# Halving ScalarE's pair units once on GpSimd instead of twice, with the vector engine summing 512 columns, and reading biases back ahead of a weight load

## The chip, the cores and the metric

The kernel runs on one core of a Trainium2 chip. The metric is the device time of one launch in microseconds (us). A separate profiled execution gives the trace from which all rows below are read; its engines are TensorE (PE, with its weight loads as PEld), the vector engine (DVE), ScalarE (ACT), GpSimd (POOL) and the queue of SyncE (SP), which issues nearly all DMAs.

## The reference, cut to what matters

The input `x` is 32 batches of 32 rows of 256 values. A conditioning block forms, for all pairs of rows of a batch, a rectified sum and adds it up over the second row; then comes a feed-forward block with ternary weights (256 to 1024 to 256), and `x` is added at the end.

```
a = x @ Wa.T ;  bpart = x @ Wb.T ;  c = relu(cond @ W3.T + b3) @ Wc.T + b1
pair = relu(a[:, :, None, :] + bpart[:, None, :, :] + c[:, None, None, :])
y = relu(sum(pair, axis=2) @ W2.T + b2)
h = layer_norm(gelu(silu(bitlinear(y, w1, b1))))
out = x + bitlinear(h, w2, b2)
```

`bitlinear` scales each row by its root mean square, rounds it to integers of -128 to 127 and multiplies it by weights rounded to -1, 0 and 1. The sum of rectified pairs is computed as half the linear sum plus half the sum of magnitudes, since relu(z) = (z + |z|) / 2.

## The kernel before, in words

The 1024 rows are cut into 8 tiles (t = 0 to 7) of 128 rows, that is four batches. A tile has 8 pair units (u = 0 to 7): one batch times one half of the 256 columns. For a unit, TensorE writes 128 columns x 1024 pair values into one of two PSUM buffers (`pair`, line 377); the buffer of unit k is written again by unit k + 2, once its reader is done. Six of the eight units are read by DVE, which sums magnitudes straight out of PSUM (`magnitudes`, line 857). Units 2 and 5 (`ACT_UNITS`) are read by ACT, which writes 1024 magnitudes to SBUF (`zabs`, line 701). POOL adds the two halves of each group of 32 (`half`, 512 columns, line 1131), waits for that, adds halves again (`fold`, 256 columns, line 1135), and DVE sums the remaining groups of 8 (line 865).

All engines run one list of instructions each, written out by hand over t and u; semaphores join them. At step (t, u) the engines work on several tiles at once: the pairs of tile t, the y projection of tile t-1, the first feed-forward matmuls and silu of t-2, layer norm and the second quantisation of t-3, the output of t-4, and the splitting of a and bpart of tile t+2 into three bf16 parts. The order of DVE in a tile is: u=0 the magnitudes (line 857), then scales of tile t-4 (line 892 waits for a root that POOL computes, line 1102) and the output of t-5 (line 933); u=1 magnitudes; u=2 a maximum; u=3 magnitudes, then another scale that waits for a root of POOL; u=4 magnitudes and silu (line 915); u=5 scales and a maximum; u=6 magnitudes and the sum of POOL's first unit; u=7 magnitudes, the sum of POOL's second unit, the split's subtraction (`rest`, line 881) and the pair sum (`sT`, line 874). The sum of POOL's unit is placed between two magnitudes, and everything after it on DVE stands behind it.

POOL's order in a tile is: u=0 `gain`, u=2 a root, `offset` and the fold of unit 2, u=5 the fold of unit 5, four small splits and a root, u=6 the root that DVE's line 892 wants at the next tile's u=0, u=7 the last part of the split (`parts`, line 1094), after which SP stores the parts to DRAM and loads them back rearranged (`stat`).

PE's order holds, after the pairs of u=1, the transposes of q1 and `project_y` (line 404), which needs `sT` and, at the first tile, the biases read back into `biasp`; it needs the magnitudes of u=1 done before it writes the pairs of u=3, and those of u=4 before the pairs of u=6.

At the start, biases `fb1` and `b2` are split into bf16 parts, stored to DRAM (lines 255 and 256) and read back three times into the rows of `biasp` (line 281). On SP, the load of the second weight `f2` (1 MB, line 278) stands ahead of these three reads; both stand behind the load of `stat` for tile 1 (lines 230 and 233). ACT is the first to use `f2` (line 803, at t=1, u=2).

Of the kernel before, what the change touches and what calls it, by code (L numbers as in the profile page):

```python
# [23 lines left out]
P = 128  # L24
ALU = mybir.AluOpType
ACT = mybir.ActivationFunctionType
AX = mybir.AxisListType.X
# [18 lines left out]
def build(nc, x, cond, W1, b1, W2, b2, W3, b3, f1, fb1, lng, lnb, f2, fb2, cst32, cst16, cstb, out):  # L46
    B, S, V = x.shape
# [13 lines left out]
    with ExitStack() as ctx:  # L61
        def sb(name, shape, dt=F32):
            return ctx.enter_context(nc.sbuf_tensor(name, shape, dt))
# [16 lines left out]
        f2raw = sb("f2raw", [P, VC, INNER])  # L80
# [44 lines left out]
        stat = sb("stat", [KROWS, DEEP, BT, NH, NH, V], BF16)  # L125
        sabs = sb("sabs", [P, 2, VC, P])
        zabs = sb("zabs", [P, 2, 1024])
        half = sb("half", [P, S, S // 2])
        fold = sb("fold", [P, 2, S, S // 4])
        sT = sb("sT", [P, 2, VC, P])  # L130
        yr = sb("yr", [P, 2, V])
        q1 = sb("q1", [P, 2, V], FP16)
# [20 lines left out]
        def col(name, t):  # L153
# [9 lines left out]
            "mid_sb lo_sb stat_in0 stat_in1 spill0 spill1 z_ps sabs_sb zabs_sb zsum_sb lin_ps sT_sb y_ps yr_sb "  # L163
            "ysq_sb yvar_sb rr1_sb q1_sb q1T_ps q1T_sb h_ps tanh_sb silu_sb gelu_sb ymax_sb top1_sb inv1_sb "
            "c1_sb undeq1_sb nmax_sb top2_sb inv2_sb c2_sb negmu_sb hsq_sb hvar_sb rstd_sb nmurs_sb half_sb "
            "fold_sb hn_sb hw_sb n_sb nsq_sb nvar_sb rr2_sb q2_sb q2_last_sb q2T_first_ps q2T_first_sb q2T_ps q2T_sb o_ps xres_in0 "
            "xres_in1 xb_sb o_sb o_out0 o_out1 b0_ps hi0_sb rest0_sb mid0_sb lo0_sb bias_out bias_back ones_sb spill_b0 stat_b0 stat_a0").split()}

        spill = (sm["spill0"], sm["spill1"])
# [36 lines left out]
        def has(t):  # L206
            return 0 <= t < TILES
# [3 lines left out]
        def _(sp):  # L211
            def load_x(t):

                if t >= 2:
                    sp.wait_ge(sm["xT_ps"], t - 1)
                sp.dma_start(xrow[:, t % 2, :], x_rows[t * P:(t + 1) * P, :].rearrange("(h r) v -> r h v", r=HB)).then_inc(x_in[t % 2], 16)

            def shuffle(t):


                sp.wait_ge(sm["lo_sb"], t + 1)
                if t >= 2:
                    sp.wait_ge(stat_in[t % 2], 16 * STAT_DMAS * turn(t - 2))
                sp.dma_start(scratch[t % 2].rearrange("a k p v -> p (a k) v"),
                             parts[:, t % 2, :, :, :].rearrange("p a k v -> p (a k) v")).then_inc(spill[t % 2], 16)
                sp.wait_ge(spill[t % 2], 16 * turn(t))
                if t >= DEEP:
                    sp.wait_ge(sm["lin_ps"], t - DEEP + 1)
                halves = KROWS // 2
                sp.dma_start(stat[0:halves, t % DEEP, :, :, :, :].rearrange("p b h o v -> p (b h) o v"),  # L230
                             scratch[t % 2, 0].rearrange("k (r c) v -> (k r) c v", r=HB).unsqueeze(2).broadcast_to([halves, BT * NH, NH, V]))\
                  .then_inc(stat_in[t % 2], 16)
                sp.dma_start(stat[halves:KROWS, t % DEEP, :, :, :, :].rearrange("p b o h v -> p b o (h v)"),
                             scratch[t % 2, 1].rearrange("k (r b h) v -> (k r) b (h v)", r=HB, b=BT).unsqueeze(2)
                             .broadcast_to([halves, BT, NH, NH * V])).then_inc(stat_in[t % 2], 16)
# [22 lines left out]
            def load_residual(g):  # L258

                rows = x_rows[g * GROUP * P:(g + 1) * GROUP * P, :]  # L260
                sp.dma_start(xb[:, g * GROUP:(g + 1) * GROUP, :], rows.rearrange("(t p) v -> p t v", p=P)).then_inc(sm["xres_in%d" % g], 16)
# [13 lines left out]
            load_x(2)  # L275
            shuffle_first()
            shuffle(1)
            sp.dma_start(f2raw[:, :, :], f2.rearrange("(c p) k -> p c k", p=P)).then_inc(sm["in_f2"], 16)
            sp.wait_ge(sm["bias_out"], 32)
            for k in range(PARTS):  # L280
                sp.dma_start(biasp[PARTS * k:PARTS * (k + 1), :], bias_scratch).then_inc(sm["bias_back"], 16)
            for t in range(BODIES):
                if has(t + 3):
                    load_x(t + 3)
                if t == 0:
                    sp.dma_start(fb2bc[:, :], fb2.partition_broadcast(P)).then_inc(sm["in_fb2"], 16)
                    load_residual(0)
                    load_residual(1)
                if t == 1:
                    sp.dma_start(lngbc[:, :], lng.partition_broadcast(P)).then_inc(sm["in_lng"], 16)  # L290
                    sp.dma_start(lnbbc[:, :], lnb.partition_broadcast(P)).then_inc(sm["in_lnb"], 16)
                if has(t + 2):
                    shuffle(t + 2)
                f = t - 5
                if has(f):
                    sp.wait_ge(sm["o_sb"], f + 1)
                    sp.dma_start(out_rows[f * P:(f + 1) * P, :], xb[:, f, :]).then_inc(o_out[f % 2], 16)
# [551 lines left out]
        def _(dve):  # L849
# [10 lines left out]
            def fold_unit(t, u):  # L860

                b, vh = divmod(u, VC)
                m = t * act_units + ACT_UNITS.index(u)
                dve.wait_ge(sm["fold_sb"], m + 1)
                nc.vector.tensor_reduce(sabs[:, t % 2, vh, b * S:(b + 1) * S], fold[:, m % 2, :, :], axis=AX, op=ALU.add)\
                  .then_inc(sm["zsum_sb"], 1)

            def pair_sum(t):
# [114 lines left out]
            for t in range(TILES):  # L983
                for u in range(UNITS):
                    if has(t) and u not in ACT_UNITS:
                        magnitudes(t, u)
                    y, m, o_ = has(t - 1), has(t - 3), has(t - 4)
# [28 lines left out]
                    if has(t) and u >= UNITS - act_units:  # L1016
                        fold_unit(t, ACT_UNITS[u - UNITS])
# [71 lines left out]
        def _(pool):  # L1089
# [34 lines left out]
            def fold_unit(t, u):  # L1124

                m = t * act_units + ACT_UNITS.index(u)
                pool.wait_ge(sm["zabs_sb"], m + 1)
                if m >= 1:
                    pool.wait_ge(sm["fold_sb"], m)
                src = zabs[:, m % 2, :].rearrange("p (i j) -> p i j", j=S)  # L1130
                nc.gpsimd.tensor_tensor(half[:, :, :], src[:, :, 0:S // 2], src[:, :, S // 2:S], ALU.add).then_inc(sm["half_sb"], 1)  # L1131
                pool.wait_ge(sm["half_sb"], m + 1)
                if m >= 2:
                    pool.wait_ge(sm["zsum_sb"], m - 1)
                nc.gpsimd.tensor_tensor(fold[:, m % 2, :, :], half[:, :, 0:S // 4], half[:, :, S // 4:S // 2], ALU.add)\  # L1135
                  .then_inc(sm["fold_sb"], 1)

            def gain(t):
                pool.wait_ge(sm["hn_sb"], t + 1)
# [33 lines left out]
            for t in range(TILES):  # L1173
                for u in range(UNITS):
                    if u == 0 and has(t - 3):
                        gain(t - 3)
                    if u == 2 and has(t - 1):
                        inverse_root(t - 1, "rr1", "yvar", "ysq", V, sm["ysq_sb"], sm["yvar_sb"], sm["rr1_sb"])
                    if u == 2 and has(t - 3):
                        offset(t - 3)  # L1180
                    if has(t) and u in ACT_UNITS:
                        fold_unit(t, u)
                    if (t, u) in ((1, 0), (1, 7)):
                        residual(u // 7)
                    if t == 0 and u == 0:
                        clip_weights(0)
                    if u == 5 and has(t - 1):
                        split_unscale(t - 1)
                    if u == 5 and has(t - 2):
                        inverse_root(t - 2, "rstd", "hvar", "hsq", INNER, sm["hsq_sb"], sm["hvar_sb"], sm["rstd_sb"])  # L1190
                        if t < LAST:
                            shift(t - 2)
                    if u == 6 and has(t - 3):
                        inverse_root(t - 3, "rr2", "nvar", "nsq", INNER, sm["nsq_sb"], sm["nvar_sb"], sm["rr2_sb"])
                    if u == 7 and has(t + 2):
                        split_low(t + 2)
                    if t == 2 and u == 1:
                        clip_weights(1)
# [56 lines left out]
```

## Time and profile before

| what | value |
|---|---|
| median of 3 runs | 162.25 us (162.21 to 163.78) |
| profiled execution | 162.35 us, its span 160.5 us |
| PE busy | 134.7 us (84%), 1116 matmuls |
| DVE busy | 120.6 us (75%), 210 instructions |
| ACT busy | 113.0 us (70%), 191 instructions |
| POOL busy | 98.9 us (62%), 142 instructions |
| half on POOL (line 1131) | 16 x 1285 ns |
| fold on POOL (line 1135) | 16 x 726 ns |
| magnitudes on DVE (line 857) | 48 x 1218 ns |

The span runs from the first to the last instruction of the trace; the time of the execution is 1.85 us longer. A share of busy time is a mean over a start (loads and weight preparation), a steady stretch of tiles and an end in which the last tile's chain runs alone, so the shares say less than the same figures of one tile.

### The profile page before, as it was taken

To read this page: it belongs to the slowest core of one execution; us is meant where nothing else is said; L and a number is where in the kernel's file an instruction comes from. 1 tells how busy PE (TensorE), PEld (TensorE's weight loads), DVE (VectorE), ACT (ScalarE), POOL (GpSimd) and SP (SyncE) were. 2 spreads that over 40 slices of the span, in tenths; PEclk is the share of its full clock that TensorE was granted. 3 is DMA by queue.
4 is the path that set the end of the run, shared out by engine and by line. 5 is a ranking of instruction groups with operands and counts; after the bars stand their busy time and mean duration, and the time that the engine had idled before them with its cause. 6 is when DMAs were issued, how large, how long until landed. Compare 5 with 4: busy or idle time off the path is not lost.

```text
span 160.5 us, 3189 instructions
## 1 busy us (share of the span) xinstructions
PE 134.7 (84%) x1116; PEld 92.7 (58%) x1123; DVE 120.6 (75%) x210; ACT 113.0 (70%) x191; POOL 98.9 (62%) x142
## 2 busy tenths in 40 slices
PE   7797978859888997996999989896989669978682
PEld 7555746645664773574578657754855542545461
DVE  0135586494599779599889889989978967698872
ACT  3234337518556799868979997996969874699670
POOL 0010007726998655998999899899979981135700
PEclk9999999999999999999999999999999995799999
DMA  4993473998894560393159039125900000000012
GB/s 117 255 336 96 133 174 77 225 344 251 136 328 124 112 125 0 98 172 63 57 123 151 0 98 172 28 65 122 178 2 33 4 0 33 2 0 0 0 37 98
DMA packets 23073, 17.53 MB, mean 109 GB/s; under 512 B 1449, under 2 KB 22505, under 8 KB 23058
## 3 DMA queue, kind: packets, MB, share of 16 engines
q1 hardware_dynamic: 21538, 16.07, 41.4%
q10 hardware_dynamic: 1520, 1.26, 2.8%
q8 instruction: 9, 0.15, 0.5%
q14 instruction: 6, 0.05, 0.1%
HBM read 13.13 MB, written 4.20 MB: 108 GB/s over the span
## 4 chain that ended last, share of the span: by engine, by line
POOL 38%; PE 17%; issue 13%; DMA 11%; DVE 8%; ACT 7%; SPq 4%; POOLq 0%; DVEq 0%; ACTq 0%
POOL half L1131 8%; POOL n L1153 6%; POOL hw L1144 6%; POOL fold L1135 5%; DMA biasp<-bias_scratch 4%; DMA scratch<-parts 4%; POOL cols L1102 4%; POOL parts L1094 4%; DMA w1raw<-in_L_cond_W_dram 3%; POOL cols L1100 2%; DVE sabs L857 2%; PE abps L404 2%; PE zps L479 2%; PE zps L511 2%; DVE hs L915 2%
## 5 line engine op out<-in xcount | busy, mean ns | idle before, releaser
L857 DVE TENSOR_REDUCE sabs<-zps 128x32 f32<-128x1024 f32 x48 | 58.3, 1218 | 11.0 <-PE zps L377 10.6
L377 PE MATMUL zps<-c,stat 96*128 96x256 bf16 x256 | 38.4, 272 | 2.5 <-ACT zabs L701 1.1
L377 PEld LDWEIGHTS zps<-c,stat 96*128 96x128 bf16 x256 | 23.6, 97 | 8.7 <-DVE sabs L857 3.2
L1131 POOL TENSOR_TENSOR half<-zabs 128x512 f32<-128x512 f32 x16 | 20.6, 1285 | 4.7 <-ACT zabs L701 3.9
L701 ACT ACTIVATE zabs<-zps 128x1024 f32<-128x1024 f32 x16 | 16.2, 1013 | 5.4 <-PE zps L377 5.4
L340 PE MATMUL xps<-c,ident 128*128 128x256 bf16 x98 | 15.0, 280 | 2.1 <-ACT th L672 0.9
L1102 POOL TENSOR_TENSOR cols<-cols,c 128x1 f32<-128x1 f32 x24 | 15.2, 634 | 2.0
L340 PE MATMUL hps<-c,ident 128*128 128x256 bf16 x80 | 13.6, 274 | 3.3 <-DMA stat<-scratch 2.7
L1100 POOL TENSOR_SCALAR cols<-cols 128x1 f32<-128x1 f32 x24 | 6.0, 250 | 11.8 <-ACT squares_h L691 6.2
L340 PEld LDWEIGHTS xps<-c,ident 128*128 128x128 bf16 x98 | 9.0, 102 | 6.0 <-ACT th L672 1.2
L1135 POOL TENSOR_TENSOR fold<-half 128x256 f32<-128x256 f32 x16 | 11.6, 726 | 1.3
L1144 POOL TENSOR_TENSOR hw<-hn,lngbc 128x1024 f32<-128x1024 f32 x5 | 11.8, 2352 | 0.4 <-ACT hn L707 0.4
L1153 POOL TENSOR_TENSOR n<-hw,lnbbc 128x1024 f32<-128x1024 f32 x5 | 11.8, 2355 | 0.0
L404 PE MATMUL abps<-w2T,sT 128*128 128x256 f32 x32 | 9.8, 433 | 1.5 <-DMA biasp<-bias_scratch 1.5
L915 DVE SCALAR_TENSOR_TENSOR hs<-th,hps 128x1024 f32<-128x1024 f32 x8 | 9.7, 1213 | 1.5 <-ACT th L672 1.4
L681 ACT ACTIVATE hg<-hs,cols 128x1024 f32<-128x1024 f32 x8 | 9.2, 1145 | 2.0 <-DVE hs L915 1.9
L1171 POOL TENSOR_SCALAR f1raw<-f1raw 128x2048 f32<-128x2048 f32 x1 | 1.9, 1892 | 13.6 <-ACT f1raw L775 13.6
L340 PEld LDWEIGHTS hps<-c,ident 128*128 128x128 bf16 x80 | 6.2, 98 | 6.8 <-DMA stat<-scratch 4.2
L672 ACT ACTIVATE th<-hps,cols 128x1024 f32<-128x1024 f32 x8 | 8.9, 1111 | 1.8 <-PE hps L437 1.8
L324 PE MATMUL abps<-w1T,xT 128*128 128x256 f32 x32 | 9.4, 419 | 0.9 <-ACT xT L628 0.8
L436 PE MATMUL hps<-t1T,q1T 128*128 128x512 bf16 x25 | 8.7, 409 | 1.4 <-issue 0.6
L1094 POOL TENSOR_TENSOR parts<-rest,parts 128x512 bf16<-128x512 f32 x6 | 6.9, 1156 | 4.7 <-ACT parts L640 4.7
(144 smaller groups left out, 290.6 us busy)
## 6 DMA issues: line engine op xcount, KB each, us to landing
stat<-scratch SPq DMA_DIRECT2D x15, 384.0 KB, 5.9
scratch<-parts SPq DMA_DIRECT2D x7, 384.0 KB, 2.7
xrow<-in_x_dram SPq DMA_DIRECT2D x8, 128.0 KB, 6.0
f1raw<-in_L_ffn_w_dram ACTq DMA_DIRECT2D x1, 1024.0 KB, 7.6
f2raw<-in_L_ffn_w_dram SPq DMA_DIRECT2D x1, 1024.0 KB, 8.3
xb<-in_x_dram SPq DMA_DIRECT2D x2, 512.0 KB, 8.0
out_dram<-xb SPq DMA_DIRECT2D x8, 128.0 KB, 1.7
w1raw<-in_L_cond_W_dram SPq DMA_DIRECT2D x2, 256.0 KB, 4.8
```

The costliest lines, as they stand in the source:

```text
L340: nc.tensor.matmul(spare, ident16[:, :], c16[:, 0:V], start=True, stop=True)
L377: last = nc.tensor.matmul(zv[:, ih * HB:(ih + 1) * HB, jh * HB:(jh + 1) * HB], stat[:, t % DEEP, b, ih, jh, vh * P:(vh + 1) * P], pairsel, ...
L404: nc.tensor.matmul(abps[:, 0, :], sT[:, t % 2, vh, :], w2T[:, vh, :], start=(vh == 0), stop=False)
L701: nc.scalar.activation(zabs[:, m % 2, :], zps[:, k % 2, :], ACT.Abs).then_inc(sm["zabs_sb"], 1)
L857: nc.vector.tensor_reduce(sabs[:, t % 2, vh, b * S:(b + 1) * S], zps[:, k % 2, :].rearrange("p (i j) -> p i j", j=S), axis=AX, op=ALU.add, ...
L915: nc.vector.scalar_tensor_tensor(hs[:, :], th[:, :], 1.0, hps[:, :, :].rearrange("p a c -> p (a c)"), ALU.add, ALU.mult)\
L1094: nc.gpsimd.tensor_tensor(parts[:, t % 2, :, 2, :], rest[:, t % 2, :, :], parts[:, t % 2, :, 1, :], ALU.subtract)\
L1102: nc.gpsimd.tensor_tensor(col(out_name, t), col(var_name, t), neghalf, ALU.pow).then_inc(done, 1)
L1131: nc.gpsimd.tensor_tensor(half[:, :, :], src[:, :, 0:S // 2], src[:, :, S // 2:S], ALU.add).then_inc(sm["half_sb"], 1)
L1135: nc.gpsimd.tensor_tensor(fold[:, m % 2, :, :], half[:, :, 0:S // 4], half[:, :, S // 4:S // 2], ALU.add)\
L1144: nc.gpsimd.tensor_tensor(hw[:, :], hn[:, t % 2, :], lngbc[:, :], ALU.mult).then_inc(sm["hw_sb"], 1)
L1153: nc.gpsimd.tensor_tensor(n[:, t % 2, :], hw[:, :], lnbbc[:, :], ALU.add).then_inc(sm["n_sb"], 1)
```

## The change

POOL now adds halves once, into a double-buffered `half` of 512 columns, and no longer waits for its own previous instruction; the second addition and the buffer `fold` are gone. The wait that kept `fold` from being overwritten before DVE had summed it now stands ahead of the one addition, on `half`. DVE sums 32 groups of 16 (512 columns) in place of 32 groups of 8 (256 columns). On SP the wait for the stored biases and their three reads stand ahead of the load of `f2`.

```
-        half = sb("half", [P, S, S // 2])
-        fold = sb("fold", [P, 2, S, S // 4])
+        half = sb("half", [P, 2, S, S // 2])
...
-            sp.dma_start(f2raw[:, :, :], f2.rearrange("(c p) k -> p c k", p=P)).then_inc(sm["in_f2"], 16)
             sp.wait_ge(sm["bias_out"], 32)
             for k in range(PARTS):
                 sp.dma_start(biasp[PARTS * k:PARTS * (k + 1), :], bias_scratch).then_inc(sm["bias_back"], 16)
+            sp.dma_start(f2raw[:, :, :], f2.rearrange("(c p) k -> p c k", p=P)).then_inc(sm["in_f2"], 16)
...
-                dve.wait_ge(sm["fold_sb"], m + 1)
-                nc.vector.tensor_reduce(sabs[:, t % 2, vh, b * S:(b + 1) * S], fold[:, m % 2, :, :], axis=AX, op=ALU.add)\
+                dve.wait_ge(sm["half_sb"], m + 1)
+                nc.vector.tensor_reduce(sabs[:, t % 2, vh, b * S:(b + 1) * S], half[:, m % 2, :, :], axis=AX, op=ALU.add)\
                   .then_inc(sm["zsum_sb"], 1)
...
                 pool.wait_ge(sm["zabs_sb"], m + 1)
-                if m >= 1:
-                    pool.wait_ge(sm["fold_sb"], m)
-                src = zabs[:, m % 2, :].rearrange("p (i j) -> p i j", j=S)
-                nc.gpsimd.tensor_tensor(half[:, :, :], src[:, :, 0:S // 2], src[:, :, S // 2:S], ALU.add).then_inc(sm["half_sb"], 1)
-                pool.wait_ge(sm["half_sb"], m + 1)
                 if m >= 2:
                     pool.wait_ge(sm["zsum_sb"], m - 1)
-                nc.gpsimd.tensor_tensor(fold[:, m % 2, :, :], half[:, :, 0:S // 4], half[:, :, S // 4:S // 2], ALU.add)\
-                  .then_inc(sm["fold_sb"], 1)
+                src = zabs[:, m % 2, :].rearrange("p (i j) -> p i j", j=S)
+                nc.gpsimd.tensor_tensor(half[:, m % 2, :, :], src[:, :, 0:S // 2], src[:, :, S // 2:S], ALU.add).then_inc(sm["half_sb"], 1)
```

## Rows read from the trace of the kernel before

**Rows 1.** The chain that ended last: its shares of the span by engine.
```profile
POOL 38%; PE 17%; issue 13%; DMA 11%; DVE 8%; ACT 7%; SPq 4%; POOLq 0%; DVEq 0%; ACTq 0%
```

**Rows 2.** Window of one tile: us, busy PE, PEld, DVE, ACT, POOL, clock, DMA.
```profile
92.50:106.50 14.00, 13.18 (x119) 9.54 (x121) 12.85 (x24) 12.66 (x23) 12.89 (x20) 1.00 0.42 85
```

**Rows 3.** Timeline of POOL, tile 5: start, us, line, out<-in, [idle before].
```profile
98.04 1.29 POOL L1131 TENSOR_TENSOR half<-zabs 128x512 f32<-128x512 f32 x1
99.41 0.72 POOL L1135 TENSOR_TENSOR fold<-half 128x256 f32<-128x256 f32 x1
...
102.31 0.19 POOL L1116 CAST undeqp<-cols 128x3 bf16<-128x3 f32 x1
...
104.85 0.55 POOL L1102 TENSOR_TENSOR cols<-cols,c 128x1 f32<-128x1 f32 x1
```

**Rows 4.** Timeline of PE: pairs u=3, u=6 of tile 5; tile 6.
```profile
93.55 0.61 PE L377 MATMUL zps<-c,stat 96*128 96x256 bf16 x4
...
99.51 0.60 PE L377 MATMUL zps<-c,stat 96*128 96x256 bf16 x4
...
107.54 0.61 PE L377 MATMUL zps<-c,stat 96*128 96x256 bf16 x4
...
112.39 0.61 PE L464 MATMUL hps<-identh,q 128*128 128x128 f16 x8 [1.42 <-DVE hs L915]
```

**Rows 5.** Timeline of DVE, from u=6 of tile 5 to u=1 of tile 6.
```profile
100.15 1.22 DVE L857 TENSOR_REDUCE sabs<-zps 128x32 f32<-128x1024 f32 x1 [0.24 <-PE zps L377]
101.29 0.41 DVE L865 TENSOR_REDUCE sabs<-fold 128x32 f32<-128x256 f32 x1
...
103.08 0.68 DVE L881 TENSOR_TENSOR rest<-abps,parts 128x512 f32<-128x512 f32 x1
...
104.00 1.22 DVE L857 TENSOR_REDUCE sabs<-zps 128x32 f32<-128x1024 f32 x1
105.43 0.21 DVE L892 TENSOR_SCALAR cols<-cols 128x1 f32<-128x1 f32 x1 [0.21 <-POOL cols L1102]
...
106.27 1.21 DVE L857 TENSOR_REDUCE sabs<-zps 128x32 f32<-128x1024 f32 x1
```

**Rows 6.** Timeline of DVE: other waits of line 892 for POOL, tiles 4 to 7.
```profile
77.45 0.21 DVE L892 TENSOR_SCALAR cols<-cols 128x1 f32<-128x1 f32 x1 [0.33 <-POOL cols L1102]
...
91.44 0.21 DVE L892 TENSOR_SCALAR cols<-cols 128x1 f32<-128x1 f32 x1 [0.50 <-POOL cols L1102]
...
109.77 0.21 DVE L892 TENSOR_SCALAR cols<-cols 128x1 f32<-128x1 f32 x1 [0.36 <-POOL cols L1102]
...
119.39 0.21 DVE L892 TENSOR_SCALAR cols<-cols 128x1 f32<-128x1 f32 x1 [0.48 <-POOL cols L1102]
```

**Rows 7.** Timeline of ACT: the sum of squares that POOL's root needs, tile 5.
```profile
103.61 0.19 ACT L714 ACTIVATION_READ_ACCUMULATOR squares_n<-n 128x1 f32 x1
```

**Rows 8.** Timeline of PE: first matmuls after the pairs of the last tile.
```profile
131.33 0.27 PE L416 MATMUL xps<-identh,q 128*128 128x128 f16 x2 [1.58 <-DVE sT L874]
```

**Rows 9.** Timelines of SP, PE, DVE and ACT around the biases.
```profile
26.73 0.62 SPq L278 DMA_DIRECT2D f2raw<-in_L_ffn_w_dram  x1
27.40 1.01 SPq L281 DMA_DIRECT2D biasp<-bias_scratch  x3
...
35.34 1.10 PE L404 MATMUL abps<-w2T,sT 128*128 128x256 f32 x4 [1.45 <-DMA biasp<-bias_scratch]
...
33.79 0.41 DVE L874 TENSOR_TENSOR sT<-xps,sabs 128x256 f32<-128x256 f32 x1
...
38.68 1.91 ACT L803 ACTIVATE t<-f2raw 128x2048 f16<-128x2048 f32 x1
```

**Rows 10.** DMA issues: KB each, median us to landing; then the landings of line 233.
```profile
f2raw<-in_L_ffn_w_dram SPq DMA_DIRECT2D x1, 1024.0 KB, 8.3
...
bias_scratch<-bias_parts SPq DMA_DIRECT2D x1, 1.5 KB, 3.9
...
DMA to landing us min/median/max: 5.9/6.2/6.7
```

More of the change, by code:

```diff
@@ L165, in build @@
             "c1_sb undeq1_sb nmax_sb top2_sb inv2_sb c2_sb negmu_sb hsq_sb hvar_sb rstd_sb nmurs_sb half_sb "
-            "fold_sb hn_sb hw_sb n_sb nsq_sb nvar_sb rr2_sb q2_sb q2_last_sb q2T_first_ps q2T_first_sb q2T_ps q2T_sb o_ps xres_in0 "
+            "hn_sb hw_sb n_sb nsq_sb nvar_sb rr2_sb q2_sb q2_last_sb q2T_first_ps q2T_first_sb q2T_ps q2T_sb o_ps xres_in0 "
             "xres_in1 xb_sb o_sb o_out0 o_out1 b0_ps hi0_sb rest0_sb mid0_sb lo0_sb bias_out bias_back ones_sb spill_b0 stat_b0 stat_a0").split()}
```

## The prediction

> **What bounds the kernel now.** I read the chain of waits first. GpSimd carries 38% of it [rows 1], and over the steady tiles it steps from one POOL instruction to the next with hardly another engine between. Read alone, that says POOL is the bound. Then I took the busy time of one steady tile: of 14.00 us PE is busy 13.18, POOL 12.89, DVE 12.85, ACT 12.66 [rows 2]. Four engines are nearly full, so the chain has named one of several that run almost in step, and I looked in the timelines for a second loop that closes without POOL.
>
> There is one, between PE and DVE, because the pair values have only two buffers. In tile 5 PE starts the pairs of u=3 at 93.55 and those of u=6 at 99.51 [rows 4]; between them no line of its timeline shows idle time. These pairs are done at 100.11 and DVE, which had waited for them, starts at 100.15 [rows 5]. This leg is PE's own work: 6.60 us. From there DVE is the one that works: magnitudes, a POOL unit's sum, magnitudes, a second such sum, `rest`, `sT`, magnitudes of the next tile, one wait for POOL's root, small scales, and magnitudes of u=1 from 106.27 to 107.48 [rows 5]. PE's next pairs of u=3 start at 107.54 [rows 4], as they need the buffer just read. This leg is 7.39 us, and the loop is 13.99.
>
> Inside it DVE waits for POOL once, 0.21 us by its idle column at 105.43 [rows 5]. Instructions of DVE that wait for nothing overlap by 0.08 (100.15 + 1.22 is 101.37, the next starts at 101.29), so without the wait the next would start 0.29 earlier. The PE-DVE loop alone is thus 13.70, only 0.29 shorter than POOL's. That margin decides what the edit is worth.
>
> **The change, part by part.** *POOL's second addition goes.* Two units with it take from 98.04 to 102.31, 4.27 us [rows 3]; two `half` alone take 2 x 1.29 = 2.58. POOL saves 1.69 us a tile and its own round falls to about 12.3. The moved wait (DVE must have summed the unit before last) costs nothing: the next tile's addition of a unit starts some 12 us after the former one (98.04 + 12.3 = 110.3), and that one's sum starts at 101.29 [rows 3, 5]. Were it late, the rest of POOL's tile would be queued behind it, its roots first, and DVE's line 892 would wait for them.
>
> *DVE's sum grows from 256 to 512 columns*, twice a tile. No row shows a 512-column sum. Below, it could cost what 256 do, nothing more than 0.41; above, what 1024 do, 1.22, that is 0.81 more [rows 5]. The nearest row is DVE's pass over 512 columns of f32, `rest`, 0.68. I take 0.68 - 0.41 = 0.27 for each, 0.54 a tile. Both stand in the DVE leg, between magnitudes that were ready without a gap, so nothing covers them.
>
> *What POOL's gain buys* is therefore only the waits of DVE for POOL's roots inside the loop: 0.33 on entering tile 4, 0.50 entering tile 5, 0.21 entering tile 6, 0.48 entering tile 7 [rows 5, 6], each plus the 0.08 of overlap. In tiles 3 to 5 the wait at u=3 lies beside PE's leg and is worth nothing. In tile 6 PE has no projections left and waits 1.42 us for DVE's silu [rows 4], so there the 0.36 at 109.77 counts too [rows 6]. Do these waits really end? POOL's root ends at 105.40 [rows 3]. It needs ACT's sum of squares, done at 103.80 [rows 7], and two short POOL steps, of which the longer is 0.55: with POOL free at once, no later than 104.90. DVE would ask at 104.00 + 0.54 + 1.14 = 105.68. So they end, with 0.8 us to spare.
>
> From the pairs of u=3 of one tile to those of the next, the edit then changes: tile 3 to 4, 0.54 - 0.41 = +0.13; 4 to 5, 0.54 - 0.58 = -0.04; 5 to 6, 0.54 - 0.29 = +0.25; 6 to 7, 0.54 - 0.44 - 0.56 = -0.46. After that comes tile 7's own pair of sums, +0.54. There PE has nothing left but to wait for `sT` (1.58 us idle) [rows 8], and the last tile's chain runs from it to the end. Sum: +0.42.
>
> *The biases.* `project_y` of tile 0 starts at 35.34, released by the read of the biases [rows 9]. Its other input, `sT`, is done at 34.20. With the three reads issued at 26.73 or soon after, they stand behind the `stat` load, which lands at most 6.7 after an issue that was over by 26.73 [rows 10], so by about 33.4; the 1 MB of `f2`, which lands at 26.73 + 8.3 = 35.0, is behind them instead of ahead. That frees 1.0 us with the restart of PE. But tile 0's two longer sums make `sT` late: 34.74, and 0.45 remains. Tile 1's sums then ask for another 0.54. I put the start at 0, bounded by -1.0 (all kept) and +1.1 (nothing gained, two tiles of 0.54).
>
> *What is moved on SP:* the load of `f2` now stands behind three issues of 1.01 us together and the wait for the stored biases, which was met at 27.40 without a stop [rows 9] (the store lands 3.9 after an issue that precedes tile 1's `stat` loads [rows 10]). So `f2` lands 1.0 to 1.7 later, 36.7 at worst. ACT first touches it at 38.68 [rows 9], 38.2 if the start moves up: 1.5 us of cover. If that went, ACT's pass and the second weight's scale behind it would slip by as much. Later SP issues keep their place.
>
> **Sum.** 162.35 (the profiled execution, 0.10 above the median of the runs, 162.25) + 0.42 + 0 = 162.8. A measurement tells about 1% from no change, 160.6 to 163.9.
>
> **The rivals.** *POOL was the bound* (faster). For it: the chain [rows 1] and a POOL timeline without gaps over four tiles. Then a tile falls until the next engine is full, DVE at 12.85 + 0.54 = 13.39 of 14.00: -0.61 in each of the four steps from tile 3 to tile 7. With +0.54 at the end and -0.45 kept at the start: 162.35 - 2.44 + 0.54 - 0.45 = 160.0. Against it: DVE can be full only if it need not wait for PE's 6.60, for which two buffers leave no room. The Trainium skill ("Perfetto Trace Analysis", Identifying the Most-Contended Engine) says to look for the engine with the highest occupancy and to relieve it first; by that rule POOL, without a gap, is the place and this rival is what should come. The trace agrees on the occupancy, but the second loop lies 0.29 under it.
>
> *The roots stay late* (slower). If POOL, though freer, still gives its root after DVE asks, for instance because ACT's squares move back behind `rest` and the split that waits for it, the 0.54 adds to every wait instead of replacing it. It decides once the root slips by more than the 0.8 us worked out above. Then four steps and the last tile pay 5 x 0.54 = 2.7: 165.1. For it: ACT is 12.66 of 14.00 full [rows 2]. Against: the squares precede the split in ACT's order.
>
> *The reads land no earlier* (the order on SP does not change what the biases wait for). Then the start gives +0.5 instead of 0 and the time is 163.3, within 1%. If instead the whole 1.0 is kept, 161.8.
>
> **How the numbers follow.** Forecast with its two start cases 0.63, of which 0.05 falls above 163.9 if a sum costs nearer 0.4 more than 0.27 (five tiles x 0.26 = +1.3); POOL's bound 0.21; late roots 0.13; something else, either way, 0.03. The forecast alone holds 161.8 to 164.1. The range takes in the middle of the first rival and stops short of the second: 160.0 to 164.5. Faster by over 1% 0.21, within 1% 0.60, slower 0.19.
>
> **What would show it.** DVE's line 865 at about 0.68 with 128x512; line 892's waits for POOL gone or under 0.1 at tiles 4 to 7, with idle time on POOL in their place; steps between pairs of u=3 of about 14.2 from tile 4 to 6. If those steps fall to 13.5, the second loop is not what I took it for; if line 892 still waits, the roots are late. `project_y` of tile 0 should start near 34.9, released by `sT`. If it is still released by `biasp`, the last rival holds.

## The result and the profile after

The change made the kernel slower: 167.0 us (median of 4 runs, 164.83 to 169.86) against 162.87, a ratio of 1.021 (95% interval 1.013 to 1.029). Run again beside the kernel before, it gave 165.55 against 162.93, ratio 1.020 (1.012 to 1.027). The forecast was 162.8 with a range of 160.0 to 164.5. Medians are of all runs, but the ratios leave out each run more than 1.5% above the fastest of its kernel; the first set's profiled execution (169.86 us) is such a run, so the lines below are of the second set's (165.57 us). Line numbers after the change are one less than before.

From the page of the changed kernel: span, busy time and share by engine, granted clock in 40 slices, the chain's shares, and two groups (busy us, mean ns of one, idle before).

```profile
span 163.7 us, 3158 instructions
...
PE 135.9 (83%) x1116; PEld 93.3 (57%) x1123; DVE 124.0 (76%) x210; ACT 113.3 (69%) x191; POOL 87.1 (53%) x126
...
PEclk9999999999999997899999999999999995699998
...
PE 48%; DVE 28%; issue 9%; ACT 8%; DMA 3%; POOL 2%; SPq 0%; DVEq 0%; ACTq 0%
...
L1130 POOL TENSOR_TENSOR half<-zabs 128x512 f32<-128x512 f32 x16 | 20.4, 1283 | 7.0 <-ACT zabs L700 7.0
...
L864 DVE TENSOR_REDUCE sabs<-half 128x32 f32<-128x512 f32 x16 | 10.8, 675 | 0.0
```

POOL has fallen from 38% of the chain [rows 1] to 2%; PE and DVE carry 76%. The new sum costs 675 ns. The clock row has a dip in the 17th and 18th slices (65.5 to 73.7) which the row of the kernel before does not have; the dip near the end is in both.

Windows of the changed kernel, columns as in [rows 2]: one tile, from its pairs of u=3 to the next tile's, then two stretches in which the clock column stands at half.

```profile
94.85:109.21 14.36, 13.30 (x122) 9.52 (x121) 13.26 (x24) 12.61 (x23) 11.44 (x17) 1.00 0.41 83
...
64.00:66.00 2.00, 2.00 (x8) 0.83 (x8) 1.32 (x2) 1.69 (x6) 2.00 (x2) 0.50 0.27 77
...
138.00:140.00 2.00, 2.00 (x8) 0.53 (x8) 0.77 (x5) 0.96 (x2) 0.94 (x4) 0.50 0.00 0
```

A tile takes 14.36 us. POOL's busy time in it fell from 12.89 [rows 2] to 11.44, DVE's rose from 12.85 to 13.26, and no engine is full.

Timeline of DVE after the change, the stretch that answers to [rows 5].

```profile
102.50 1.23 DVE L856 TENSOR_REDUCE sabs<-zps 128x32 f32<-128x1024 f32 x1 [0.24 <-PE zps L376]
103.64 0.68 DVE L864 TENSOR_REDUCE sabs<-half 128x32 f32<-128x512 f32 x1
104.24 1.22 DVE L856 TENSOR_REDUCE sabs<-zps 128x32 f32<-128x1024 f32 x1
105.37 0.68 DVE L864 TENSOR_REDUCE sabs<-half 128x32 f32<-128x512 f32 x1
...
106.56 0.42 DVE L873 TENSOR_TENSOR sT<-xps,sabs 128x256 f32<-128x256 f32 x1
106.89 1.22 DVE L856 TENSOR_REDUCE sabs<-zps 128x32 f32<-128x1024 f32 x1
108.02 0.21 DVE L891 TENSOR_SCALAR cols<-cols 128x1 f32<-128x1 f32 x1
...
108.85 1.22 DVE L856 TENSOR_REDUCE sabs<-zps 128x32 f32<-128x1024 f32 x1
```

Line 891 no longer waits for POOL's root. DVE ends the magnitudes of u=1 at 110.07 (108.85 + 1.22). Timeline of POOL in the same tile: it now waits for ACT where DVE used to wait for it.

```profile
104.32 0.19 POOL L1099 TENSOR_SCALAR cols<-cols 128x1 f32<-128x1 f32 x1 [1.15 <-ACT squares_h L690]
...
106.24 0.19 POOL L1099 TENSOR_SCALAR cols<-cols 128x1 f32<-128x1 f32 x1 [0.81 <-ACT squares_n L713]
...
107.38 1.16 POOL L1093 TENSOR_TENSOR parts<-rest,parts 128x512 bf16<-128x512 f32 x1 [0.32 <-ACT parts L639]
```

Timeline of PE after the change: tile 0's `project_y`, the entry into tile 3 up to its pairs of u=3, then the stretches from `sT` to the pairs of u=3 in tiles 5 and 6, and the last tile's transposes and `project_y`.

```profile
34.91 1.13 PE L403 MATMUL abps<-w2T,sT 128*128 128x256 f32 x4 [0.91 <-DVE sT L873]
...
62.79 0.27 PE L415 MATMUL xps<-identh,q 128*128 128x128 f16 x2 [1.00 <-DVE sT L873]
...
63.14 1.58 PE L403 MATMUL abps<-w2T,sT 128*128 128x256 f32 x4
...
67.51 0.61 PE L376 MATMUL zps<-c,stat 96*128 96x256 bf16 x4
...
92.76 0.27 PE L415 MATMUL xps<-identh,q 128*128 128x128 f16 x2 [1.00 <-DVE sT L873]
...
95.90 0.61 PE L376 MATMUL zps<-c,stat 96*128 96x256 bf16 x4
...
107.12 0.27 PE L415 MATMUL xps<-identh,q 128*128 128x128 f16 x2 [1.00 <-DVE sT L873]
...
110.26 0.61 PE L376 MATMUL zps<-c,stat 96*128 96x256 bf16 x4
...
134.49 0.27 PE L415 MATMUL xps<-identh,q 128*128 128x128 f16 x2 [2.11 <-DVE sT L873]
...
134.85 1.60 PE L403 MATMUL abps<-w2T,sT 128*128 128x256 f32 x4
```

From the transposes (line 415) to the pairs of u=3 PE takes 3.14 us in both tiles, without a wait. Counted from the start of `sT` on DVE it is 3.70 (106.56 to 110.26), while DVE's own instructions reach the end of u=1 after 3.51: PE's list of instructions, not DVE's, closes the loop. The same stretch of PE in the kernel before (first `project_y` and the pairs of u=3 of tile 3; then line 416 to the pairs of u=3 in tiles 4, 5, 6, 7; the pairs of tiles 5 and 6 stand in [rows 4]):

```profile
62.91 1.13 PE L404 MATMUL abps<-w2T,sT 128*128 128x256 f32 x4
...
65.78 0.61 PE L377 MATMUL zps<-c,stat 96*128 96x256 bf16 x4
...
76.13 0.27 PE L416 MATMUL xps<-identh,q 128*128 128x128 f16 x2
...
79.27 0.61 PE L377 MATMUL zps<-c,stat 96*128 96x256 bf16 x4
...
89.96 0.27 PE L416 MATMUL xps<-identh,q 128*128 128x128 f16 x2 [0.28 <-DVE sT L874]
...
104.23 0.27 PE L416 MATMUL xps<-identh,q 128*128 128x128 f16 x2 [0.47 <-DVE sT L874]
...
117.93 0.27 PE L416 MATMUL xps<-identh,q 128*128 128x128 f16 x2 [0.40 <-DVE sT L874]
...
121.50 0.61 PE L377 MATMUL zps<-c,stat 96*128 96x256 bf16 x4
```

From line 416 to the pairs of u=3 the four tiles take 3.14, 3.59, 3.31 and 3.57 us. I read it so that only what goes beyond 3.14 was lost to POOL's roots: 0, 0.45, 0.17 and 0.43 (`e4` below tests it). That is the main reading of this case, and it could have been had from the trace before.

Where the 3.2 us of span went (160.5 to 163.7), from these starts and those of tile 4's and tile 7's pairs after the change (81.54 and 124.13):

| stretch | before | after | difference | forecast |
|---|---|---|---|---|
| to `project_y` at tile 2's end | 62.91 | 63.14 | +0.23 | 0 |
| from there to tile 3's pairs of u=3 | 2.87 | 4.37 | +1.50 | 0 |
| pairs of u=3, tile 3 to 4 | 13.49 | 14.03 | +0.54 | +0.13 |
| tile 4 to 5 | 14.28 | 14.36 | +0.08 | -0.04 |
| tile 5 to 6 | 13.99 | 14.36 | +0.37 | +0.25 |
| tile 6 to 7 | 13.96 | 13.87 | -0.09 | -0.46 |
| tile 7's pairs to its transposes | 9.83 | 10.36 | +0.53 | +0.54 |
| from there to the end | 29.17 | 29.21 | +0.04 | 0 |

Two things came on top of the forecast's +0.42: about 1.0 in the loop and 1.5 where the clock stood at half. The experiments take them in turn.

### The profile page after: what moved, and what is told of

Its sections match the earlier page's. It is cut to its first block, busy times and chain, and to the rows that moved or that the text cites. A ratio compares the mean times of both kernels' runs of the same rounds, so it can differ in the third digit from the quotient of the medians.

```text
span 168.0 us, 3165 instructions
## 1 busy us (share of the span) xinstructions
PE 139.9 (83%) x1123; PEld 94.0 (56%) x1123; DVE 124.1 (74%) x210; ACT 113.5 (68%) x191; POOL 86.9 (52%) x126
## 4 chain that ended last, share of the span: by engine, by line
PE 46%; DVE 27%; issue 9%; ACT 7%; DMA 5%; SPq 3%; POOL 1%; DVEq 0%; ACTq 0%
DVE sabs L856 13%; PE zps L376 9%; PE abps L403 5%; PE hps L435 5%; DVE sabs L864 5%; DMA w2raw<-in_L_cond_W_dram 5%; PE hps L339 4%; PE abps L330 4%; PE hps L436 3%; DVE hs L914 3%; PE abps L323 3%; PE abps L333 3%; DVE sT L873 2%; DVE cols L919 2%; PE xps L339 2%
## 5 line engine op out<-in xcount | busy, mean ns | idle before, releaser
L376 PE MATMUL zps<-c,stat 96*128 96x256 bf16 x256 | 40.0, 280 | 3.7 <-DVE sabs L856 2.7
L339 PE MATMUL hps<-c,ident 128*128 128x256 bf16 x80 | 15.3, 304 | 0.7 <-DVE t1T L1001 0.5
L435 PE MATMUL hps<-t1T,q1T 128*128 128x512 bf16 x32 | 11.8, 456 | 0.0
L864 DVE TENSOR_REDUCE sabs<-half 128x32 f32<-128x512 f32 x16 | 10.8, 675 | 0.0
L639 ACT ACTIVATE parts<-rest 128x512 bf16<-128x512 f32 x7 | 4.4, 629 | 9.1 <-DVE rest L880 9.0
L339 PEld LDWEIGHTS hps<-c,ident 128*128 128x128 bf16 x80 | 7.3, 109 | 4.6 <-issue 1.0
```

The costliest lines, as they stand in the source:

```text
L339: nc.tensor.matmul(spare, ident16[:, :], c16[:, 0:V], start=True, stop=True)
L376: last = nc.tensor.matmul(zv[:, ih * HB:(ih + 1) * HB, jh * HB:(jh + 1) * HB], stat[:, t % DEEP, b, ih, jh, vh * P:(vh + 1) * P], pairsel, ...
L435: nc.tensor.matmul(hps[:, half, :], q1T[:, t % 2, c, :], t1T[:, c, cs], start=(c == 0), stop=False)
```

## The experiments

My theory from the two traces: (1) the loop is longer by DVE's added 0.54 a tile, less what POOL's waits had truly cost; (2) the rest is TensorE's clock. Rivals: the order on SP did it, POOL's relief was spoilt by something new, or the sum costs more than its own duration.

**The change again, and its two parts.** `e1` is the changed kernel as it is. `e2` keeps only the order on SP (the reads of `biasp` ahead of `f2`), with POOL's two additions; `e3` keeps only the single addition and the 512-column sum, with `f2` ahead of the reads:

```
 e3, against the changed kernel
+            sp.dma_start(f2raw[:, :, :], ...).then_inc(sm["in_f2"], 16)
             sp.wait_ge(sm["bias_out"], 32)
             for k in range(PARTS): ...
-            sp.dma_start(f2raw[:, :, :], ...).then_inc(sm["in_f2"], 16)
```

> The changed kernel itself, to see in a second profile which parts of its loss stay. Loop theory (PE and DVE alternate on two pair buffers, and DVE's two longer sums, 0.27 each, lie in that loop): steps between the pairs of u=3 of 14.0 to 14.4 us from tile 3 to 6 again, 2 us more than before from tile 3 to the end, and 164 to 165 in all. Clock theory (longer pauses of PE bring its granted clock down in tile 2, and the start with it): the granted clock falls again between 50 and 60 us; if it does not fall in this profile, the time is under 164.

> The kernel before with only the three bias reads put ahead of the load of f2; GpSimd still adds halves twice. Loop theory: project_y of tile 0 starts at 34.3 instead of 35.3, of which 0 to 1.0 us is kept: 161.3 to 162.3. Rival, that the order on SP costs the start its time (a later f2, ACT's pass behind it): slower than before by 1 to 2 us, 163.5 to 164.5, with ACT's first pass over f2 released by its DMA.

> The changed kernel with the load of f2 back ahead of the bias reads: halves added once, DVE sums 512 columns. Loop theory: about 0.5 to 1 us slower than the whole change, 165 to 166, as project_y of tile 0 is released by the biases again. Rival, that the order on SP is what costs: back to 162.5.

Measured: `e1` 165.55 us, 1.020 (1.012 to 1.027); `e2` 162.17 of 12 runs, 0.998 (0.993 to 1.002); `e3` 165.45 of 8, 1.021 (1.014 to 1.027). The halves alone carry the loss. In `e1` the clock fell at 64 us, not at 50 to 60 as expected of it. `e3` was to be 0.5 to 1 us slower than the change; its `project_y` of tile 0 is released by the biases again (at 35.13), but its time does not show it. Timeline of PE in `e2`:

```profile
34.96 1.13 PE L404 MATMUL abps<-w2T,sT 128*128 128x256 f32 x4 [0.64 <-DVE sT L874]
```

`project_y` of tile 0, now released by `sT`, was expected at 34.3. Counted from DVE's first magnitudes after its wait for PE (30.27 before, 30.97 in `e2`) it comes after 3.99 us in place of 5.07, so the order on SP did give the 1.0 us that was forecast; the stretch ahead of it took 0.70 longer in that execution. Over twelve runs no change in time can be told.

**The sum of 256 columns put back without the second addition.** DVE reads half of what POOL leaves, so that this kernel leaves out half of each of these sums:

```
-  nc.vector.tensor_reduce(sabs[...], half[:, m % 2, :, :], ...)
+  nc.vector.tensor_reduce(sabs[...], half[:, m % 2, :, 0:S // 4], ...)
```

> The changed kernel, but DVE sums only the first 256 of the 512 columns that GpSimd hands over (half of each of these sums is left out), so GpSimd's gain stays and DVE's longer sum is gone. Loop theory: the steps between pairs of u=3 fall by 0.54 to about 13.7 to 13.8 from tile 3 to 6 and the whole time by 16 x 0.27 at most: 160.5 to 161.5, faster than before by 1 us. Rival, GpSimd's round or its changed wait is what costs: the steps stay at 14.0 to 14.4 and the time at 164 to 165.

Measured: 160.66 us, 0.983 (0.974 to 0.993). The group of the sum on the page, and two successive pairs of u=3 in the timeline of PE:

```profile
L864 DVE TENSOR_REDUCE sabs<-half 128x32 f32<-128x256 f32 x16 | 6.5, 409 | 0.0
```

```profile
92.38 0.61 PE L376 MATMUL zps<-c,stat 96*128 96x256 bf16 x4
...
106.21 0.61 PE L376 MATMUL zps<-c,stat 96*128 96x256 bf16 x4
```

The loop without POOL's waits and without the longer sums is 13.83, not the 13.70 of the forecast; with the sums it is 14.36, which is 0.53 more, two times 675 - 409 = 266 ns. So each sum costs its own duration and nothing else. From tile 3 to tile 7 the four steps between pairs of u=3 are 13.49, 13.83, 13.83 and 13.34 here, less than before by 0, 0.45, 0.16 and 0.62, with no wait of DVE for POOL in them: POOL's waits were worth 1.23 us in all, and step by step what PE's stretches say (0.62 is 0.43 and the 0.20 by which PE's wait for silu shrinks, 1.42 [rows 4] to 1.22). (Its span, 156.6, is 3.9 under that of the kernel before; the rest is an earlier start, 0.72 at tile 3's pairs, and an end without the lower clock, 27.2 us from the last transposes on in place of 29.2.)

**POOL's relief taken back, the long sum kept.** POOL adds halves a second time into a buffer that nobody reads, and waits for it as it used to:

```
+  pool.wait_ge(sm["half_sb"], m + 1)
+  nc.gpsimd.tensor_tensor(spare_fold, half[:, m % 2, :, 0:S // 4], half[:, m % 2, :, S // 4:S // 2], ALU.add)
+  ...
```

> The changed kernel, but GpSimd still does its second addition of 256 columns, into a buffer that nobody reads: DVE's cost stays and GpSimd's relief is gone. Loop theory: the PE-DVE loop of 14.36 is longer than GpSimd's round of 13.99, so the steps of project_y from tile 3 to 5 stay at 14.36 and the time is that of the whole change, 165 to 166; in this kernel GpSimd's relief buys nothing there. Rival, that GpSimd's relief is what holds the change at 165: steps of 14.6 and more, 167 and up.

Measured: 164.74 us of 4 runs, 1.012 (1.001 to 1.022). Timeline of PE, pairs of u=3 in tiles 5 and 6:

```profile
94.51 0.61 PE L377 MATMUL zps<-c,stat 96*128 96x256 bf16 x4
...
108.87 0.61 PE L377 MATMUL zps<-c,stat 96*128 96x256 bf16 x4
```

14.36, to the hundredth what the change has; the other steps from tile 3 to 7 are the change's too (14.03, 14.36 and 13.88). Once DVE's sums are longer, POOL's 1.45 us a tile buy nothing in the steady loop. The time came out under the 165 to 166 expected; this profile has no lower clock in tile 3.

**PE's way shortened.** If PE's instructions between `sT` and the pairs of u=3 set 14.36, taking one filling matmul pair out of them (the one ahead of the pairs of u=2, from tile 4 on; its output is not used) must bring back the 14.24 that DVE's own way gives:

```
-  if k >= 1 and u != 3 and ...
+  if k >= 1 and u != 3 and not (u == 2 and t >= 4) and ...
```

> The changed kernel without the two filling matmuls (0.22 us) that PE runs ahead of the pairs of u=2, from tile 4 on. If the loop closes through PE's own instructions from sT to the pairs of u=3 (3.70 us, DVE's way being 3.58), the steps of project_y fall by 0.12 from 14.36 to 14.24 and no further. If it closes through DVE, they stay at 14.36. If fewer matmuls bring the granted clock down, steps of 15 and more appear.

Timeline of PE, pairs of u=3 of tile 5, transposes and pairs of tile 6:

```profile
96.22 0.61 PE L376 MATMUL zps<-c,stat 96*128 96x256 bf16 x4
...
107.44 0.27 PE L415 MATMUL xps<-identh,q 128*128 128x128 f16 x2 [1.00 <-DVE sT L873]
...
110.44 0.61 PE L376 MATMUL zps<-c,stat 96*128 96x256 bf16 x4
```

From the transposes the pairs come after 3.00 in place of 3.14, and the step is 14.22, 0.14 less. The filling pair had taken 0.23 (108.75 to 108.98 in `e1`); the rest does not come back, since DVE ends the magnitudes of u=1 at 110.38 here and the pairs start 0.06 later. So the second way round the loop is real, and only 0.14 longer than DVE's. In time the gain is smaller than the noise of the runs: 164.73 us of 4, 1.012 (1.002 to 1.021).

**Which tiles pay.** The single addition from tile 3 on (`e5`), below tile 3 (`e6`), or in one unit alone, the one of tile 4 and u=2 (`e8`); the other units keep two additions and the sum of 256:

```
+  def single(m): return t >= 3          # e5;   e6: t < 3;   e8: (t, u) == (4, 2)
...
-  src = half[:, m % 2, :, :]
+  src = half[:, m % 2, :, :] if single(m) else fold[:, m % 2, :, :]
```

> Biases read back first; GpSimd adds halves once (DVE sums 512 columns) only from tile 3 on, twice in tiles 0 to 2 as before. Two parts of the loss are told apart. Loop theory: the steps from tile 3 to the end keep their loss (+0.9 from tile 3 to 7, +0.5 in tile 7), so 163.2 to 164.0. Clock theory (the longer sums of tiles 1 and 2 lengthen PE's pauses and the granted clock falls at tile 2 or 3, 1.5 us or more): the granted clock stays at its high level up to tile 3 here, the start is as with the biases alone, and the time is about 1.5 to 2 us under that of the whole change. If the clock is not tied to those sums, it falls here as well and the time is 165.

> The counterpart: halves added once in tiles 0 to 2 only, twice from tile 3 on. Loop theory alone: 0.3 us more than with the biases alone, 162.3 to 162.8, and the steps from tile 3 on are those of the kernel before. With the clock theory: the granted clock falls between 50 and 70 us and the pairs of u=3 of tile 3 start 1.5 us later or more: 164 to 165.

> The biases alone, and halves added once in a single unit, that of tile 4, u=2. GpSimd gains 0.85 us just before DVE waits for its roots, DVE loses 0.27 once. Loop theory: the waits of line 892 on entering tiles 5 to 7 were worth 1.3 us on the loop, so 0.6 to 1.0 us faster than the biases alone, 161.2 to 161.6. Rival, that GpSimd's relief never reaches the loop: 0.3 slower, 162.4.

Measured: `e5` 164.8 us against 162.98 (6 runs from 161.62 to 167.04, without a ratio; 163.2 to 164.0 was expected); `e6` 162.91 of 12, 0.997 (0.991 to 1.002), expected at 162.3 to 162.8 without a lower clock; `e8` 161.71 of 6, 0.988 (0.981 to 0.996), expected at 161.2 to 161.6. In its steps `e5` has the loop's part of the loss alone: from one `project_y` to the next 14.11, 14.36, 14.36, 13.87 and 13.51 against 13.57, 13.83, 14.28, 13.69 and 13.40, together +1.44. In `e6` the first two steps are longer by 0.37 and 0.30; from tile 3 on POOL no longer keeps DVE waiting, and the steps that no lower clock touches are 13.83, 13.83 and 12.97. The lower clock in tile 3 of its profile (16.47 us between pairs of u=3 in place of 13.49) gave POOL time to catch up as well, so this alone does not show that the three tiles did it.

`e8` is the surprise. Timeline of DVE: line 904 is the one that waited for POOL's root (892 before), in tile 4 at u=3 and then at tile 5's start.

```profile
81.61 0.21 DVE L904 TENSOR_SCALAR cols<-cols 128x1 f32<-128x1 f32 x1 [0.47 <-POOL cols L1114]
...
91.13 0.21 DVE L904 TENSOR_SCALAR cols<-cols 128x1 f32<-128x1 f32 x1
```

Its pairs of u=3, in the timeline of PE, tiles 4 to 7:

```profile
79.27 0.61 PE L384 MATMUL zps<-c,stat 96*128 96x256 bf16 x4
...
93.37 0.61 PE L384 MATMUL zps<-c,stat 96*128 96x256 bf16 x4
...
107.19 0.61 PE L384 MATMUL zps<-c,stat 96*128 96x256 bf16 x4
...
120.53 0.61 PE L384 MATMUL zps<-c,stat 96*128 96x256 bf16 x4
```

One dropped addition ends every later wait up to tile 7. The steps are 14.10, 13.82 and 13.34 against 14.28, 13.99 and 13.96: -0.18 (0.27 paid, 0.45 got back), -0.17 and -0.62. These are the three values read above from PE's stretches (0.45; 0.17; 0.43 plus the 0.20 that PE's wait for silu shrinks by). `e7` (below) shows the same from another side: POOL does all its additions, but PE loses 1.6 us to a lower clock at 76 us, and the next two steps are 13.83 and 13.34. POOL, once 0.7 us ahead, was not late again in the three tiles that were left of `e8`; dropping the addition in all 16 units makes DVE pay 0.27 sixteen times for the same relief. The three steps are 0.97 us of the 2.7 by which the span of `e8` (157.8) is shorter; the rest lies in the end, which here too ran without the lower clock (27.4 us).

**TensorE's clock.** The profile of the kernel before, and those of `e2`, `e4`, `e5`, `e8` and `e9`, show no lower clock in tiles 2 and 3; those of the change (both), `e3` and `e6` do. In these four the sums of tiles 0 to 2 are long, and PE waits longer ahead of `project_y`: 1.00 in place of 0.73 at the entry into tile 3. But `e10`, also with long sums, shows no fall there, `e11` one only in tile 4, and `e1` has 1.00 and more at every later tile without one. And kernels with short sums (in `e9` all but one) fall in later tiles: `e9` in tile 6 (a step of 14.21 where `e8` has 13.34), and `e7` in tile 4:

```profile
75.73 1.99 PE L404 MATMUL abps<-w2T,sT 128*128 128x256 f32 x4
```

So a profile or two do not tie the fall to the long sums; the runs' mean granted clock does so better. All ten runs of the change lie at 0.969 or below; of the 80 runs of the kernel before that stand beside the experiments, from 0.935 to 1.0, 46 do. To see whether pauses of PE do it I filled some with matmuls whose output is not used (256 columns each by the trace, where the expectations say 512 and 128): `e7` the last long pause, 12 matmuls, in `e2`; `e14` the same in the change; `e13` in the change the pause ahead of `project_y`, 3 matmuls a tile.

```
 e7, e14: after the loop over tiles, ahead of the last tile's transposes and `project_y`
+  spin(hps[:, 0, 0:V], 12)
 e13: at u=1 of each tile, ahead of the transposes
+  pe.wait_ge(sm["rest_sb"], min(t + 1, TILES - 1) + 1)
+  spin(abps[:, 0, :], 3)
```

> The biases alone, and 12 matmuls without a use put into PE's pause before the last tile's transposes (1.6 us idle). Clock theory: the granted clock no longer falls behind that pause, its matmuls keep the time that the same lines have earlier (project_y 1.13 instead of 1.1 to 1.9), and the kernel is up to 2 us faster than with the biases alone, 160.2 to 161. If the fall has another cause, nothing changes: 162.2.

> The change with three more matmuls of 128 columns on PE in each tile, in the idle time ahead of the transposes at u=1, once `rest` is done (their output is not used). What the change alone does: steps of 13.77, 14.46, 15.61, 14.36, 14.36, 13.88, 13.50 between the starts of project_y, the long one with the granted clock at its lower level in tile 3, and a mean granted clock of at most .969 in all its runs. Theory A, PE's longer pause ahead of project_y brings the clock down: no step over 14.5 from tile 2 to 3, mean granted clock of some runs above .97 and the time 1.0 to 1.5 us under the change's, 164.0 to 164.6. Theory B, the clock does not hang on this pause: a step over 15 in one of the tiles as before, mean granted clock at most .969, and 165.3 to 166.0.

> The change with twelve matmuls of 512 columns in PE's last long pause (output not used), as in the run that had them with the biases' edit alone. There the end, from the last product of the first layer's transposes to the last instruction, was 27.2 us without a lower clock and 29.2 with it. Theory A, the change's loss beyond the loop is a fall of the clock that comes in the steady tiles: the end falls to about 27.4, the time by 1.4 to 2.0, to 163.6 to 164.2, and the step of over 15 stays in the tiles. Theory B, the chip grants a certain mean clock whatever PE does: the time stays within 0.5 us of 165.5 and the fall only moves.

Measured: `e7` 160.83 us of 12 runs, 0.989 (0.984 to 0.994), where `e2` had 0.998; `e13` 163.16 of 12, 1.003 (1.000 to 1.007); `e14` 163.6 of 12, 1.003 (0.999 to 1.007). So either filling takes the change from 1.020 to 1.003. The mean granted clock moves with it: ten of twelve runs of `e13` are above 0.97 (0.968 to 0.998), eleven of twelve of `e14` (0.949 to 1.0). Not all of this gain belongs to the change, as the same filling helped `e2`. With the end filled in both, the halves still cost 1.0033 / 0.9888 = 1.015 (`e14` against `e7`), some 2.4 us, and without it 1.0197 / 0.9976 = 1.022 (`e1` against `e2`), some 3.6 us. So about 1.2 us of the halves' loss is the clock; this is rough, as each ratio is uncertain by half a per cent or more. The 2.4 us left agree with what the steps at full clock add up to, 2.6: 0.54 in tile 0, 0.36 and 0.30 in the next two, 1.43 from tile 3 on. The clock rows of the pages of `e13` and of `e14`:

```profile
PEclk9997899999999999998799999999999999999999
```

```profile
PEclk9999985899999999999999999999999999999999
```

The fall near the end is gone from both, and with it 2.1 us: from the last tile's transposes to the last instruction 27.1 us, where [rows 8] to the end is 29.17. (The profiles of `e4` and `e8` lack it too, with nothing filled, so one profile does not show that the filling took it away.) In each a fall remains at another place, in the start (slices 4 and 5; 6 to 8), and in `e13` a short one at the entry into tile 4. Timeline of PE of `e13` there:

```profile
63.51 0.50 PE L339 MATMUL abps<-c,ident 128*128 128x256 bf16 x3 [0.58 <-DVE rest L883]
...
75.67 0.61 PE L339 MATMUL hps<-c,ident 128*128 128x256 bf16 x2 [1.01 <-DMA stat<-scratch]
76.07 1.06 PE L376 MATMUL zps<-c,stat 96*128 96x256 bf16 x4
```

At 63.51 the filling matmuls split PE's pause, and `project_y` behind them keeps its 1.13 us. At 75.67, after a pause of 1.01 for a DMA, four matmuls of pairs take 1.06 in place of 0.60. So my theory that the pause ahead of `project_y` alone brings the clock down is too narrow: the mean clocks came out as it said, but a step of 14.98 remains from tile 2 to 3, where it allowed none over 14.5, and the time is under its 164.0 to 164.6, since in this profile the larger gain came at the end, where no matmul had been added. And `e14` speaks against the rival that the chip grants a set mean whatever PE does, yet the fall in tile 3 that was to stay had gone as well. What is shown is that filling a pause of PE raises the mean granted clock of the executions; which pause decides in a given run stays open. The Trainium skill ("TensorE: Matmul & The Clock Gate", What's actually happening) says that the lower rate is the default and that activity releases it. The filled kernels agree: no run of the change is above 0.969, ten of `e13` and eleven of `e14` are above 0.97.

**A version that beats both.** `e9` joins the one unit of `e8` with the filled end of `e7` (both with the new order on SP); `e12` also drops the filling pair ahead of u=2; `e15` adds the three matmuls of `e13` to `e9`.

> The two gains together: halves added once in the single unit of tile 4, u=2, and 12 matmuls without a use in PE's pause before the last tile's transposes, with the biases read back first. If they are separate (GpSimd's lateness on the one hand, the granted clock on the other): 159.5 to 160.5, about 2 to 3 us under the kernel before. If the single unit had already removed what the fill removes (in its profile the granted clock did not fall in the tail): no faster than the better of the two, 160.8.

> The two gains together, and PE without its two filling matmuls ahead of the pairs of u=2 from tile 4 on. The PE path from sT sets the steps at 13.83 there, and without the fill DVE's way of 13.70 takes over: 0.1 us less in each of two or three tiles, 159.2 to 160.2. If the granted clock falls for want of these matmuls: slower than without this cut by 1 us or more.

> The kernel with one once-added unit in tile 4 and the filled end, which gave 160.05 us, with three more matmuls of 128 columns in each tile ahead of the transposes at u=1 (output not used). Theory A, the pause ahead of project_y brings the clock down in some runs: mean granted clock at .98 or more in more of the runs, and the time 0.3 to 1.0 us less, 159.1 to 159.8. Theory B, the pause is not it: 160.0 to 160.4, and the matmuls cost up to 0.2 us a tile where PE's way round the loop binds, up to 161.5.

Measured: `e9` 160.05 us of 6 runs, 0.983 (0.975 to 0.990); `e12` 161.47 of 12, 0.981 (0.974 to 0.988); `e15` 160.35 of 6, 0.987 (0.982 to 0.992). `e9` is faster than the kernel before by 1.7% and than the change by 3.6% (0.9825 / 1.0197). Over `e7` or `e8` alone its gain lies within the intervals. The two additions to it bring nothing that can be told apart: `e12` has steps down to 13.68 where `e9` has 13.83, but not the 159.2 to 160.2 us that were expected of it, and `e15` filled the pause at no gain in time.

## Why the prediction was wrong

**What held.** The sum of 512 columns: 0.68 forecast, 675 ns measured, and 0.27 more each, 0.54 a tile with nothing covering it (tile 7: +0.53). DVE's waits for POOL's roots ended, with idle time on POOL in their place. `project_y` of tile 0 was forecast near 34.9, released by `sT`: it starts at 34.91, released by `sT`. The reason was right, the figure in part luck: in the first profile of the change the same start lies at 36.96. Counted from the first magnitudes ahead of it, it comes after 4.53 and 4.52 us in the two, where the kernel before has 5.07. `f2` later on SP cost nothing (`e2`). POOL's saving, put at 1.69 us a tile, was 1.45 of busy time; no later figure hung on the difference. That a loop of PE and DVE binds, and not POOL, was right too.

**The step that failed first: what POOL's gain buys.** I took each wait at its full length plus 0.08, 0.41 + 0.58 + 0.29 + 0.44 + 0.56 = 2.28, because DVE's way from `sT` to the magnitudes of u=1 was the only way I followed. They were worth 0, 0.45, 0.17, 0.43 and 0.20 by PE's stretches, together 1.25, and 1.23 by `e4`. Behind `sT` a second way runs on PE (transposes, `project_y`, its bias, a filling pair, pairs of u=2, the first half of the next product), 3.70 us long, and PE comes to the pairs of u=3 no sooner. In tile 4 it already bound, so the wait of 0.33 there [rows 6] was worth nothing. The loop without POOL is 13.83 and not 13.70 (`e4`), with the sums 14.36 and not 14.24; `e11` takes 0.14 out of PE's way and comes to 14.22. This is 1.0 us of the miss.

**The step that was missing: the granted clock.** The sum had no term for it. In the profiled execution the clock stood at its lower level at the entry into tile 3 (`project_y` 1.58 in place of 1.13), which cost 1.50 us. `e13` and `e14`, which fill pauses, bring 1.7% back in time, of which 0.9% comes back in `e2` as well; the change's own share is about 1.2 us by these ratios. The forecast gave PE's longer waits no price, since PE does not bind while it waits. That these waits cause the fall at that place is not shown.

**The start**, put at 0 within -1.0 to +1.1, came out at +0.23 by `project_y` of tile 2.

With 0.42 + 1.0 + 0.23 + 1.50 the 3.2 us between these two profiles are accounted for.

**The rivals.** *POOL was the bound* falls: POOL idles 1.15 + 0.81 + 0.32 us in tile 5 after the change, and giving it back its second addition (`e10`) leaves the step at 14.36. The Trainium skill ("Perfetto Trace Analysis", Identifying the Most-Contended Engine) says of the engine with the highest occupancy: "Optimize this engine first." Here that led the wrong way: POOL's busy time of a tile fell by 1.45 us and the tile grew by 0.37. `e4`, where the relief costs DVE nothing, shows its real worth, 1.23 us over four tiles. *The roots stay late* gave 165.1, near what was measured, but by a mechanism that did not occur: line 891 does not wait in tiles 4 to 7. *The reads land no earlier* falls, as `sT` releases `project_y` in the change and in `e2`.

## What to carry to other kernels

A wait on a busy engine is worth what the consumer behind it loses, not its length: follow every way from the common producer to the next shared resource, here from `sT` over DVE and over PE, and take the longest one that is left. If an engine is late by a fixed amount, relieve it once where that puts it ahead, and look whether it falls back; in this kernel one of sixteen units shortened three steps by 0.97 us, all sixteen lengthened the loop by 1.4. And a pause of TensorE may cost even off the path: in `e1` the clock fell to half soon after the pauses of 1.00 us (up to 62.79) and of 2.11 (up to 134.49), though not after the same 1.00 before 92.76 and 107.12.

## What the runs showed of the hardware that was not expected

The mean granted clock of whole executions comes in steps: 74 of the 80 runs of the kernel before lie near 1.0, 0.988, 0.977, 0.967 or 0.957, with median times of 160.97, 161.61, 162.37, 162.92 and 163.57 us, so that each step is 0.6 to 0.8 us longer. In the changed kernel's profile two stretches stand at 0.50: one of about 3 us at 64 to 67, and one of about 7 us at 135 to 142, the latter costing 2 us at the end.

Matmuls that compute nothing useful, put where PE waits anyway, shortened the kernel: twelve of them took `e2` from 0.998 to 0.989. In the profiles with a filling the clock also stood high at places other than the filled one, which profiles without any filling show now and then.
